# Weighted edge sums of a graph attention kernel: two heads (gate: four) by one matmul, kept as 64x130 blocks

## The edit

Where one matmul took one head (32 weights by 65 columns), one now takes two (64 weights by 130 columns), so that each output block also holds products of one head's weights with the other head's rows, which are not used. In the gate one matmul takes all four heads (128 by 20). The sums in SBUF get twice (gate: four times) the columns, and for them lie over the space of the transposed features. The load that starts them fetches both heads' columns for each head's partitions. VectorE adds 130 columns instead of 65 for a chunk. Four PSUM banks instead of two hold a pair of groups, two of them shared with the tables made at the start. The division is merged with the 16 block copies, all of which are on VectorE.

```
+def heads_at_once(width):
+    return HEADS if width == 16 else 2
...
+    wide, tall = at_once * w1, at_once * DB
-    ps_s = [m.psum[4 + s][:, 0:QD * w1].rearrange("p (t w) -> p t w", t=QD) for s in range(2)]
+    ps_s = [[m.psum[4 + s + t // 2 * 2][:, t % 2 * wide:(t % 2 + 1) * wide] for t in range(QD)] for s in range(2)]
...
-            sp.dma_start(acc[DB * h:DB * (h + 1), :, :], table[:, h * w1:(h + 1) * w1].rearrange("(s d) c -> d s c", d=DB)).then_inc(acc_in, 16)
+            first = h // at_once * wide
+            sp.dma_start(acc[DB * h:DB * (h + 1), :, :], table[:, first:first + wide].rearrange("(s d) c -> d s c", d=DB)).then_inc(acc_in, 16)
...
-            nc.vector.scalar_tensor_tensor(acc[:, b, :], acc[:, b, :], f.fac[s][:, t:t + 1], ps_s[s % 2][:, t, :], ALU.mult, ALU.add).then_inc(taken, 1)
+            nc.vector.scalar_tensor_tensor(acc[:, b, :], acc[:, b, :], f.fac[s][:, t:t + 1], ps_s[s % 2][t], ALU.mult, ALU.add).then_inc(taken, 1)
...
+            if isinstance(q, int) and q == 0:
+                pe.wait_ge(ready, 1)
             for t in range(QD):
-                for h in range(HEADS):
-                    ins = nc.tensor.matmul(ps_s[s % 2][DB * h:DB * (h + 1), t, :], f.p[s % 2][:, t, DB * h:DB * (h + 1)],
-                                           rows[s][:, t, h * w1:(h + 1) * w1], start=True, stop=True)
+                for g in range(HEADS // at_once):
+                    ins = nc.tensor.matmul(ps_s[s % 2][t][tall * g:tall * (g + 1), :], f.p[s % 2][:, t, tall * g:tall * (g + 1)],
+                                           rows[s][:, t, g * wide:(g + 1) * wide], start=True, stop=True)
...
-    chain.next(nc.vector.tensor_tensor(acc[:, :, 0:dh], acc[:, :, 0:dh], den.unsqueeze(2).to_broadcast([P, NS, dh]), ALU.mult))
...
+    for h in range(HEADS):
+        by = den[DB * h:DB * (h + 1), :].rearrange("p (t j) -> p t j", j=4)
+        part = own[h].rearrange("p (t j) w -> p t j w", j=4)
+        for j in range(4):
+            ins = nc.vector.tensor_tensor(at_node(out, h, j, dh), part[:, :, j, 0:dh], by[:, :, j].unsqueeze(2).to_broadcast([DB, NT, dh]), ALU.mult)
+    chain.next(ins)
...
-            ins = nc.scalar.copy(at_node(xt, h, j, dh), acc[DB * h:DB * (h + 1), :, :].rearrange("p (t j) w -> p t j w", j=4)[:, :, j, 0:dh])
...
-        chain.next(nc.vector.tensor_tensor(xt, xt, m.bias[:, :].unsqueeze(1).to_broadcast([P, NT, D]), ALU.add))
+        chain.next(nc.vector.tensor_tensor(xt, mean, m.bias[:, :].unsqueeze(1).to_broadcast([P, NT, D]), ALU.add))
...
+    m.wide = sb("wide", [P, one + two])
+    m.xt = m.wide[:, 0:one].rearrange("p (k n) -> p k n", k=2)
+    m.acc = m.wide[:, one:one + two].rearrange("p (t d) -> p t d", t=NT + 1)
```

More of the change, by code:

```diff
@@ L662, in _, with weighted_sums @@
             nc.tensor.matmul(ps[c % PS], f.hot[c % PS][:, :], f.rows[c % RS][:, :], start=True, stop=True).then_inc(summed, 1)
+def weighted_sums(m, width):
+    w1, at_once = width // HEADS + 1, heads_at_once(width)
+    flat = m.acc[:, :, :].rearrange("p t d -> p (t d)") if at_once == HEADS else m.wide[:, :]
+    return flat[:, 0:NS * at_once * w1].rearrange("p (s w) -> p s w", s=NS)
+def heads_at_once(width):
+    return HEADS if width == 16 else 2
 def attend_edges(nc, block, m, name, width, table, at_dram, nch, lows, rows_in, bucket, own_hot, starts, trip_count):
@@ L670, in attend_edges @@
     w1 = dh + 1
+    at_once = heads_at_once(width)
+    wide, tall = at_once * w1, at_once * DB
     hw = HEADS * w1
@@ L680, in attend_edges @@
     rows = [f.rows[s][:, :, 0:rw] for s in range(U)]
-    acc = m.acc[:, :, :].rearrange("p t d -> p (t d)")[:, 0:NS * w1].rearrange("p (s w) -> p s w", s=NS)
+    acc = weighted_sums(m, width)
     ps_z = [m.psum[s] for s in range(2)]
     ps_p = [m.psum[2 + s] for s in range(2)]
-    ps_s = [m.psum[4 + s][:, 0:QD * w1].rearrange("p (t w) -> p t w", t=QD) for s in range(2)]
+    ps_s = [[m.psum[4 + s + t // 2 * 2][:, t % 2 * wide:(t % 2 + 1) * wide] for t in range(QD)] for s in range(2)]
     ps_self, ps_dst = m.psum[6][:, 0:nch], m.psum[7][:, 0:nch]
@@ L924, in _, with attended @@
         chain.next(nc.vector.tensor_tensor(m.x[:, :, :], m.x[:, :, :], m.bias[:, :].unsqueeze(1).to_broadcast([P, NT, D]), ALU.add))
-def attended(nc, m, chain, width):
-    dh = width // HEADS
-    acc = m.acc[:, :, :].rearrange("p t d -> p (t d)")[:, 0:NS * (dh + 1)].rearrange("p (s w) -> p s w", s=NS)
+def attended(nc, m, chain, width, out):
+    w1, at_once = width // HEADS + 1, heads_at_once(width)
+    dh = w1 - 1
+    acc = weighted_sums(m, width)
     den = m.den[:, :, :].rearrange("p t h -> p (t h)")
-    chain.next(nc.vector.tensor_scalar(den, acc[:, :, dh], 1e-16, None, ALU.add))
+    own = [acc[DB * h:DB * (h + 1), :, h % at_once * w1:(h % at_once + 1) * w1] for h in range(HEADS)]
+    for h in range(HEADS):
+        ins = nc.vector.tensor_scalar(den[DB * h:DB * (h + 1), :], own[h][:, :, dh], 1e-16, None, ALU.add)
+    chain.next(ins)
     chain.next(nc.vector.reciprocal(den, den))
-    chain.next(nc.vector.tensor_tensor(acc[:, :, 0:dh], acc[:, :, 0:dh], den.unsqueeze(2).to_broadcast([P, NS, dh]), ALU.mult))
-    pairs = [(acc[DB * h:DB * (h + 1), :, :].rearrange("p (t j) w -> p t j w", j=4)[:, :, j, 0:dh], h, j) for h in range(HEADS) for j in range(4)]
-    return pairs
+    for h in range(HEADS):
+        by = den[DB * h:DB * (h + 1), :].rearrange("p (t j) -> p t j", j=4)
+        part = own[h].rearrange("p (t j) w -> p t j w", j=4)
+        for j in range(4):
+            ins = nc.vector.tensor_tensor(at_node(out, h, j, dh), part[:, :, j, 0:dh], by[:, :, j].unsqueeze(2).to_broadcast([DB, NT, dh]), ALU.mult)
+    chain.next(ins)
 def at_node(out, h, j, dh):
@@ L944, in finish_layer @@
 def finish_layer(nc, block, m, name, layer, bias_in):
-    loaded, steps, scaled, moved = (m.sem(f"{name}_{s}") for s in ("loaded", "steps", "scaled", "moved"))
+    loaded, steps = (m.sem(f"{name}_{s}") for s in ("loaded", "steps"))
     xt = m.hidden
-    dh = D // HEADS
-    SHARE = 7
+    mean = m.work[:, 0:NT * D].rearrange("p (t d) -> p t d", t=NT)
     @block.sync
@@ L954, in _ @@
         sp.dma_start(m.bias[:, :], bias_in.partition_broadcast(P)).then_inc(loaded, 16)
[L956 to L961, removed]
-            ins = nc.scalar.copy(at_node(xt, h, j, dh), acc[DB * h:DB * (h + 1), :, :].rearrange("p (t j) w -> p t j w", j=4)[:, :, j, 0:dh])
-        ins.then_inc(moved, 1)
     @block.vector
@@ L967, in _ @@
         chain = Chain(dve, steps)
[L968 to L973, removed]
+        attended(nc, m, chain, D, mean)
         dve.wait_ge(loaded, 16)
-        chain.next(nc.vector.tensor_tensor(xt, xt, m.bias[:, :].unsqueeze(1).to_broadcast([P, NT, D]), ALU.add))
+        chain.next(nc.vector.tensor_tensor(xt, mean, m.bias[:, :].unsqueeze(1).to_broadcast([P, NT, D]), ALU.add))
         if layer == 0:
@@ L1022, in _ @@
         chain = Chain(dve, steps)
-        for part, h, j in attended(nc, m, chain, W):
-            ins = nc.vector.tensor_copy(at_node(agg, h, j, W // HEADS), part)
-        chain.next(ins)
+        attended(nc, m, chain, W, agg)
         dve.wait_ge(loaded, 48)
@@ L1362, in memory @@
     m.xn = sb("xn", [P, NT, D])
-    m.xt = sb("xt", [P, 2, NT * P])
-    m.hidden = m.xt[:, :, :].rearrange("p k n -> p (k n)").rearrange("p (t d) -> p t d", t=NT)
-    m.acc = sb("acc", [P, NT + 1, D + 4 * HEADS])
+    one, two = 2 * NT * P, (NT + 1) * (D + 4 * HEADS)
+    m.wide = sb("wide", [P, one + two])
+    m.xt = m.wide[:, 0:one].rearrange("p (k n) -> p k n", k=2)
+    m.hidden = m.wide[:, 0:one].rearrange("p (t d) -> p t d", t=NT)
+    m.acc = m.wide[:, one:one + two].rearrange("p (t d) -> p t d", t=NT + 1)
     m.den = sb("den", [P, NT, HEADS])
```

## What the kernel has to compute

```
h     = (x @ W).reshape(n, H, C)
e     = leaky_relu((h*a_src).sum(-1)[src] + (h*a_dst).sum(-1)[dst], 0.2)
m     = segment_max(e, dst);  ex = exp(e - m[dst])
denom = segment_sum(ex, dst)
out   = segment_sum(h[src] * (ex / (denom[dst] + 1e-16))[:, :, None], dst) + b
```

## Baseline

| what | value |
|---|---|
| profiled execution, its span | 5094.53 us, 5092.8 us |
| busy PE / PEld / DVE / ACT / POOL | 3021.2 / 1801.9 / 3243.2 / 1878.3 / 2858.6 us |
| gathers for the wide layers (L709) | 1368, mean 1003 ns, idle before them 1132.4 us (845.5 us of it before the first of each loop) |
| gathers for the gate (L709) | 288, from 1767.0 to 2175.0 us, mean 1118 ns |
| sums, matmul (L886) | 13248, mean 294 ns; a group of 32 takes 1.10 us as one stretch |
| sums, VectorE (L743) | 1656, mean 269 ns; 281 ns median, 207 ns least |
| wait of the first L743 for the load of `acc` | 12.8 us in 3 waits |
| load of `acc` (L697) | 12 for the wide layers, 812.5 KB each |
| granted TensorE clock in the wide loops | 0.54 to 0.57 |

### One profiled run, no edit

How to read it: one execution, slowest core, us unless ns; L and a number is a source line. 1 busy time by engine, 2 the same in 40 slices (tenths; PEclk the granted TensorE clock), 3 DMA queues, 4 the chain that set the end, 5 groups by cost and what they waited for, 6 DMA issues and landing times. The chain is left out here.

```text
span 5092.8 us, 84219 instructions
## 1 busy us (share of the span) xinstructions
PE 3021.2 (59%) x22141; PEld 1801.9 (35%) x22141; DVE 3243.2 (64%) x8605; ACT 1878.3 (37%) x6577; POOL 2858.6 (56%) x2704
## 2 busy tenths in 40 slices
PE   0217106868887555569956666466666566665194
PEld 0201001113333333357734444344444334443173
DVE  8799999985555455532246666646666556666625
ACT  0000000000000176721117777637777367776220
POOL 1887887727776077700007777437777177775100
PEclk9659658975665555579975555565555655555597
DMA  1100000013333100000015333343333253333000
GB/s 70 31 1 2 4 0 1 2 64 105 105 105 93 8 10 9 9 20 19 0 44 123 104 105 104 66 107 103 105 105 102 51 126 105 104 104 81 19 1 27
DMA packets 201198, 297.75 MB, mean 58 GB/s; under 512 B 110659, under 2 KB 140318, under 8 KB 201022
## 3 DMA queue, kind: packets, MB, share of 16 engines
q0 software_dynamic: 108656, 245.98, 19.1%
q1 hardware_dynamic: 92398, 50.07, 3.9%
HBM read 272.84 MB, written 23.05 MB: 58 GB/s over the span
## 5 line engine op out<-in xcount | busy, mean ns | idle before, releaser
L709 POOL DMA_INDIRECT work<-table_att,work x1368 | 1372.7, 1003 | 1132.4 <-ACT work L807 716.4
L878 PE MATMUL psum<-ident,work 128*128 128x128 f32 x1656 | 558.0, 474 | 480.0 <-ACT work L831 479.0
L418 POOL DMA_INDIRECT sorted<-stage_rec,stage_row x400 | 679.6, 1699 | 177.2 <-issue 97.1
L728 DVE TENSOR_TENSOR work<-work 128x512 f32<-128x512 f32 x414 | 287.2, 694 | 647.2 <-issue 301.9
L886 PE MATMUL psum<-work 128*32 128x65 f32 (+1 forms) x13248 | 417.4, 294 | 313.8 <-ACT work L838 288.7
L493 ACT ACTIVATE stats<-stats 128x25 f32<-128x25 f32 x5 | 1.1, 223 | 1623.1 <-DVE stats L483 1623.1
L831 ACT ACTIVATE work<-work 128x128 f32<-128x128 f32 x1656 | 529.1, 391 | 139.0 <-DVE work L748 138.3
L878 PEld LDWEIGHTS psum<-ident,work 128*128 128x128 f32 x1656 | 301.5, 182 | 779.6 <-ACT work L831 609.5
L821 ACT ACTIVATE work<-psum,work 128x128 f32<-128x128 f32 x1656 | 472.3, 369 | 266.7 <-DVE work L757 260.9
L651 POOL DMA_INDIRECT work<-table_sum,index x415 | 395.7, 953 | 212.0 <-issue 103.6
L662 PE MATMUL psum<-work 128*128 128x256 f32 x830 | 437.7, 642 | 121.9 <-DMA work<-table_sum,index 48.9
(11 more groups left out here) (300 smaller groups left out, 4495.8 us busy)
## 6 DMA issues: line engine op xcount, KB each, us to landing
work<-table_att,work POOLq DMA_INDIRECT x1368
table_att<-acc SPq DMA_DIRECT2D x75, 132.0 KB
acc<-table_att SPq DMA_DIRECT2D x12, 812.5 KB
work<-table_sum,index POOLq DMA_INDIRECT x415, 2.7
sorted<-stage_rec,stage_row POOLq DMA_INDIRECT x400, 2.1
sorted<-work SPq DMA_DIRECT2D x8, 622.5 KB, 8.2
work<-sorted SPq DMA_DIRECT2D x8, 622.5 KB, 7.4
work<-table_gate,work POOLq DMA_INDIRECT x288
```

Of the source, the lines that this page charges most:

```text
L418: nc.gpsimd.indirect_dma_start(out=rec_dram[s * half + f], out_offset=bass.IndirectOffsetOnAxis(ap=m.stage_row[s][:, f:f + 1], axis=0), in ...
L709: nc.gpsimd.indirect_dma_start(out=rows[s][:, t, :], out_offset=None, in_=table[:, 0:rw], in_offset=bass.IndirectOffsetOnAxis(ap=f.index[s ...
L878: nc.tensor.transpose(ps_p[s % 2][:, t * P:(t + 1) * P], f.pt[s % 2][:, t, :], m.ident[:, :]).then_inc(turned2, 1)
```

## Timing with the edit

New time over old: 1.0212, so slower.

The kernel with the change takes 5197.14 us (median, 5191.19 to 5200.9) beside 5088.34 us (5082.88 to 5092.69): ratio 1.0212, 95% interval 1.0201 to 1.0223, 109 us slower. The profiled execution has a span of 5197.2 us instead of 5092.8 us, so 104.4 us have to be found in the two traces.

The account below looks back on a forecast made before the run. The prediction took GpSimd to bound the wide edge loops. It added 70 us for stretched gathers, 27 us for the finish and 15 us for the load, +112 us in all, giving 5200 us (5110 to 5310).

Parts of the forecast that it names:

- GpSimd is the bound of the wide loops: Wide edge loops: GpSimd's gathers, busy 153.2 us and idle 47.6 us from 3500 to 3700 us, set 5.15 us a group.
- saved matmuls are worth nothing there: Wide edge loops: no saved matmul shortens the 5.15 us that a group costs.
- the stretched gathers: Wide edge loops: a later leaky relu stretches the next gather, likely 0.2 us a group, 70 us (35 to 135) over 342 groups.
- the load: Start of each wide layer: the doubled load of the sums makes the first add wait about 5 us more, 15 us together.
- the finish: End of each wide layer: 16 products at 1.7 us, 27 us instead of about 18, +9 us three times, 27 us.
- The step: Load of the sums: the first add already waits 12.8 us in 3 waits; doubling adds about 5 us per layer, 15 us.
- the longer sum matmul: Wide loops, TensorE: 1.9 us a group instead of 1.10, bringing compute from 4.3 to about 5.1 us, just level with GpSimd.
- The gate: Gate: 15 columns more and fewer matmuls, a change near 0.

## Afterwards

### Why the time came out as predicted, and which terms did not

**The main cause.** The change is 109 us slower chiefly because of two side effects, not of the matmul that it merges. The load that starts the sums fetches 130 columns for each head's partitions instead of 65; it comes some 20 us later in each of the three wide layers, and GpSimd, which sets the pace, stands still once per layer (17.2, 18.9 and 19.5 us). Put alone into the kernel before, this load costs 47 us (5141.53 beside 5094.15 us); taken out of the kernel after, it gives back about 53 us. The merged division, put alone into the kernel before, costs 34 us (5128.11 us). The two together are 81 us; the wider products and adds are left with 20 to 28 us (the kernel after with the old load is 54 us above before, less 34; or 109 less 81). The traces show some 16 us of these, 11 in the gathers and 4.6 between the last gather and the division; the rest is within the intervals of the ratios, some 8 us either way. No run had the wider products alone.

**Right: GpSimd is the bound of the wide loops, and saved matmuls are worth nothing there.** The loop has half as many sum matmuls (16 instead of 32 in a group), and the gathers take no less time. The prediction's sum, 112 us, came near the measured 109 us, but two of its terms were wrong and nearly cancelled: some 60 us too much for the stretched gathers, some 35 too little for the load, and 7 to 10 too little for the finish. The agreement of the total is luck.

**Wrong: the load was priced at 15 us for three layers; it cost about 50.** The step saw that the first add already waited (12.8 us in 3 waits) and then guessed a few us more. It could have been worked out. From the start of the load to the first add 31.5 us passed before (2664.78 to 2696.24, four loads of 812.5 KB). What the add is late beyond the lead that GpSimd can build up stops GpSimd. That lead is some 8 groups at 5.0 us, 40 us, as the trace after shows: first gather at 2664.70, standstill from 2705.28. Little of it was spare: before, the sums that free the slot for the ninth group ended at 2702.11 in the first wide layer, and GpSimd had done the eighth group at 2707.83, 5.7 us later (2.9 and 2.7 us in the other two layers). With the doubled load the first add came 50.8 us after the load's start (2663.83 to 2714.66), 19 us more than before, and nearly all of that became standstill.

**Wrong: the stretched gathers were priced at 70 us; they cost 11.** The prediction saw that a gather (L724 in the kernel after) which starts during VectorE's leaky relu (L763) is held up, and took it that a later leaky relu reaches further into the next gather. The leaky relu did come later: the add went from 281 to 349 ns as predicted, and the median time from the start of the masking to that of the next leaky relu from 3.06 to 3.21 us. But the hold-up has a sharp edge. Three successive groups of the kernel after, in the timeline:

```profile
3605.91 0.95 POOL L724 DMA_INDIRECT work<-table_att,work  x1 [0.30 <-issue]
3606.10 0.68 DVE L763 SCALAR_TENSOR_TENSOR work<-work 128x512 f32<-128x512 f32 x1
...
3610.69 0.68 DVE L763 SCALAR_TENSOR_TENSOR work<-work 128x512 f32<-128x512 f32 x1
3610.93 1.27 POOL L724 DMA_INDIRECT work<-table_att,work  x1 [0.30 <-issue]
...
3615.78 0.68 DVE L763 SCALAR_TENSOR_TENSOR work<-work 128x512 f32<-128x512 f32 x1
3616.28 1.01 POOL L724 DMA_INDIRECT work<-table_att,work  x1 [0.30 <-PE psum L903]
```

The first gather starts 0.19 us ahead of the leaky relu and takes its plain 0.95 us, although the relu lies wholly within it. The second starts 0.24 us after the relu and takes 1.27 us, the third 0.50 us after it and takes 1.01 us. So a later relu costs more until it starts behind the gather's start, and then nothing. Of the 1368 gathers of the kernel after, 475 started ahead of a relu or a masking that then began within them, and none of these took more than 0.97 us. The prediction also left out the masking (L728 before, L743 after), which like the leaky relu reads both its inputs from SBUF: by what VectorE was doing 0.1 us after a gather's start, the relu stretched the gathers by 52 us in all before and 59 after, the masking by 18 and 22. The adds, with one input in PSUM, stretched hardly any (2 of 271). Measured against the undisturbed 953 ns, the stretches cost a group 0.20 us before and 0.23 us after, where the prediction had added 0.2. Over all 1368 gathers the mean went from 1003 to 1012 ns. The new load alone leaves it at 1001 ns and the wide products with the old load give 1013 ns, so these 11 us belong to the wide products. A held gather also shifts GpSimd, and so its own next meeting with the relu, which may be why the loss stayed small; how the phase settles was not tried by itself.

The Trainium skill, SBUF — State Buffer, "SBUF: two separate sides", has VectorE and GpSimd share a port pair, which the one that starts first holds for its whole instruction; VectorE takes part with two SBUF inputs, as the leaky relu has, and then only against a GpSimd instruction that reads SBUF, as the gather reads its row numbers. The second and third gather above agree with it in part: they end 0.32 and 0.06 us late, where 0.44 and 0.18 us of the relu were left. The first differs: the gather starts first and the relu within it still takes its usual 0.68 us, so no hold over the whole instruction is seen there.

**Nearly right: the finish at 27 us; it cost 34 alone and 36.6 in the trace.** Each product took 1.82 us and not 1.7, the sum with 1e-16 in four parts 1.0 us instead of 0.25, and the copies that ScalarE shared were given up. The division of 128 partitions at once, 6.82 us, became, with the copies, products of 32 partitions by 1600 columns, 16 of them in a row (29.27 us): a division that had used all partitions now uses a quarter of them at a time.

**Off the path: the longer sum matmul.** It was priced at 1.9 us a group against 1.10 us, and this was taken to bring compute from 4.3 to 5.1 us a group, level with GpSimd. The first half came true: where the granted clock is 0.50, the level of 1.2 GHz, a group's sum matmuls take 2.00 us after and 1.10 us before. The second did not. Right after the gap, where compute works off its backlog, these are the leaky relus of three successive groups, and the window from the first to the third:

```profile
2716.49 0.69 DVE L763 SCALAR_TENSOR_TENSOR work<-work 128x512 f32<-128x512 f32 x1
...
2720.73 0.69 DVE L763 SCALAR_TENSOR_TENSOR work<-work 128x512 f32<-128x512 f32 x1 [0.53 <-ACT work L836]
...
2725.30 0.69 DVE L763 SCALAR_TENSOR_TENSOR work<-work 128x512 f32<-128x512 f32 x1
```

```profile
2716.50:2725.30 8.80, 6.19 (x38) 4.92 (x40) 7.33 (x24) 6.86 (x27) 2.19 (x3) 0.50 0.05 16
```

They stand 4.24 and 4.57 us apart, at a granted clock of 0.50, so compute stayed ahead of GpSimd even at the lower level. Later in the loops the granted clock was higher than before besides. Windows of the kernel before and of the kernel after in the second wide layer (us; busy time and instructions of PE, PEld, DVE, ACT and POOL; granted clock, DMA share, GB/s):

```profile
3480.00:3960.00 480.00, 322.30 (x3683) 212.25 (x3682) 321.53 (x1013) 370.14 (x1382) 367.53 (x370) 0.50 0.40 104
```

```profile
3520.00:4000.00 480.00, 342.18 (x2186) 233.43 (x2184) 336.98 (x1001) 365.98 (x1365) 369.06 (x365) 0.72 0.39 103
```

370 gathers in 480 us before and 365 after: the loop past its start is 1.4% slower there, with TensorE's granted clock at 0.72 and not at 0.50.

**The gate.** As predicted about nothing: its gathers ran from 1767.0 to 2175.0 us before and from 1767.5 to 2172.1 us after, 3 us less.

### What to carry to other kernels

When a change widens a buffer, follow every transfer that fills it: a load that an otherwise idle wait used to cover becomes a standstill once it outlasts the lead that the pacing engine can build up, here about 40 us, of which all but 3 to 6 us were already used. Look for the cause of a gap by going back through the releasers until one engine waits for a DMA; the last name in the row (here TensorE) is only the messenger. A merged operation that runs on 32 partitions at a time can cost more than the two passes that it replaces, here 31.2 us instead of 18.9 a layer.

### What the runs showed of the hardware that was not expected

- The load of doubled pieces (260 to 520 bytes, as many of them) took 50.8 us from its start to the first add instead of 31.5 us beside the same gathers (first wide layer): twice the bytes in 1.6 times the time. The Trainium skill, DMA: Bandwidth & Descriptors, "Specifications", puts the least transfer for full rate at 512 bytes; the rate did rise across that size (3.3 MB in 31.5 us, 106 GB/s, to 6.7 MB in 50.8 us, 131 GB/s), but nowhere near enough to make the doubling free. With the old pieces of 260 bytes, in the kernel after with the old load, one of the three loads took 39.1 us, so these times vary.
- With 64-partition sum matmuls the granted clock over the wide loops was 0.71 to 0.74 (1.2 and 2.4 GHz in turn), with the 32-partition ones 0.50 (1.2 GHz; the 0.54 to 0.57 in the table of before are of windows that reach outside the loops), at a TensorE busy time of 342.18 and 322.30 us of 480. It was 0.50 in both kernels that had the old matmuls with the new load or the new finish, and 0.71 to 0.73 with the new matmuls and the old load, so it goes with the matmuls; why is open. A group's 16 of them took 2.00 us at the low level and 1.11 us at the high one.
